# Waiting for the last four stores behind the closing barrier of the block

### What does this kernel compute?

```python
x = x + ffn(cond(x, zX, zY, zR), W1, b1, W2, b2, scale)

def cond(y, zX, zY, zR):                # batch, 1024, 512
    return zX * lap_x(y) + zY * lap_y(y) + zR * y * (1.0 - y)

def ffn(x, W1, b1, W2, b2, scale):
    lt = x[:, 1:17]
    even, odd = lt[:, ::2, :], lt[:, 1::2, :]
    m1 = (even[:, :4, :, None] * odd[:, :4, None, :]).reshape(B, 2048, 512)
    m2 = (even[:, 4:, :, None] * odd[:, 4:, None, :]).reshape(B, 512, 2048)
    h = einsum('bsd,hd->bsh', x, W1) + scale * einsum('bsd,bhd->bsh', x, m1) + b1
    h = gelu(h, approximate=False)
    return einsum('bsh,oh->bso', h, W2) + scale * einsum('bsh,boh->bso', h, m2) + b2
```

### Which lines change?

The block is no longer closed with the kernel's outer context. It gets an `ExitStack` of its own, which is closed explicitly after the last engine's part, and the four waits on `d_o[t]`, which ended SyncE's part of the block, are now issued on SyncE behind that close. They wait for the same values as before. No store, no computation and no other wait differs.

```diff
--- before.py
+++ after.py
@@ -227,7 +227,8 @@
                 return ph[i % 2 if lt else 2 + i % 2]
             return ph[i % 4 if lt else (i + 2) % 4]
 
-        block = ctx.enter_context(nc.Block())
+        program = ExitStack()
+        block = program.enter_context(nc.Block())
 
         @block.sync
         def _(e):
@@ -491,8 +492,6 @@
                         load_X(b + 2, 2)
             for t in range(4):
                 store_out(B - 1, 1, t)
-            for t in range(4):
-                e.wait_ge(d_o[t], 16 * 2 * B)
 
         @block.gpsimd
         def _(e):
@@ -1610,6 +1609,15 @@
             for t in range(4):
                 ev(B - 1, 1, t)
 
+        program.close()
+
+
+        def stored(e):
+            for t in range(4):
+                e.wait_ge(d_o[t], 16 * 2 * B)
+
+        stored(nc.sync)
+
 
 _INS = ["xT", "xs", "x", "xn", "pk", "w1", "w2", "b2"]
```

### What did one profiled run look like?

How to read it: one execution, slowest core, us unless ns; L and a number is a source line. 1 busy time by engine, 2 the same in 40 slices (tenths; PEclk the granted TensorE clock), 3 DMA queues, 4 the chain that set the end, 5 groups by cost and what they waited for, 6 DMA issues and landing times.

```text
span 1335.6 us, 17133 instructions
## 1 busy us (share of the span) xinstructions
PE 1330.8 (100%) x5904; PEld 1100.7 (82%) x5904; DVE 1034.6 (77%) x1775; ACT 795.1 (60%) x1376; POOL 256.5 (19%) x258
## 2 busy tenths in 40 slices
PE   9999999999999999999999999999999999999998
PEld 7888888888888888888888888888888888888887
DVE  8878799858897688976899668996689957665343
ACT  7644567645775556754677546675467754666442
POOL 1000122301232012320132201331022310232000
PEclk9999999999999999999999999999999999999999
DMA  7764388777777577876768667786767866776661
GB/s 245 194 155 151 80 206 213 202 214 204 185 207 200 184 213 198 208 192 200 206 189 221 181 219 191 194 218 182 222 177 215 209 183 200 162 193 162 173 196 48
DMA packets 140069, 253.51 MB, mean 190 GB/s; under 512 B 13648, under 2 KB 37456, under 8 KB 139984
## 3 DMA queue, kind: packets, MB, share of 16 engines
q1 hardware_dynamic: 121888, 200.91, 46.9%
q0 software_dynamic: 17520, 49.81, 22.2%
q10 hardware_dynamic: 576, 1.72, 0.4%
HBM read 189.34 MB, written 63.05 MB: 189 GB/s over the span
## 4 chain that ended last, share of the span: by engine, by line
PE 99%; DVE 0%; POOL 0%; issue 0%; DVEq 0%; POOLq 0%
PE po L640 17%; PE po L638 17%; PE po L639 17%; PE ph L624 15%; PE ph L626 15%; PE ph L622 15%; PE ph L603 1%; PE ph L632 0%; PE ph L665 0%; PE po L582 0%; PE po L696 0%; DVE xr L1348 0%; PE po L596 0%; PE ph L596 0%; PE po L588 0%; PE po L590 0%
## 5 line engine op out<-in xcount | busy, mean ns | idle before, releaser
L638 PE MATMUL po<-W2h,gh 128*128 128x512 f32 x1020 | 396.8, 389 | 0.0
L639 PE MATMUL po<-W2l,gh 128*128 128x512 f32 x1020 | 396.8, 389 | 0.0
L640 PE MATMUL po<-W2h,gl 128*128 128x512 f32 x1020 | 396.8, 389 | 0.0
L622 PE MATMUL ph<-yh,W1h 128*128 128x512 f32 x896 | 348.5, 389 | 0.0
L624 PE MATMUL ph<-yl,W1h 128*128 128x512 f32 x896 | 348.5, 389 | 0.0
L626 PE MATMUL ph<-yh,W1l 128*128 128x512 f32 x896 | 348.5, 389 | 0.0
L640 PEld LDWEIGHTS po<-W2h,gl 128*128 128x128 f32 x1020 | 191.5, 188 | 39.8
L639 PEld LDWEIGHTS po<-W2l,gh 128*128 128x128 f32 x1020 | 191.4, 188 | 39.8
L638 PEld LDWEIGHTS po<-W2h,gh 128*128 128x128 f32 x1020 | 191.4, 188 | 39.7
L622 PEld LDWEIGHTS ph<-yh,W1h 128*128 128x128 f32 x896 | 168.2, 188 | 35.0
L624 PEld LDWEIGHTS ph<-yl,W1h 128*128 128x128 f32 x896 | 168.2, 188 | 34.9
(11 more groups left out here) (123 smaller groups left out, 1370.9 us busy)
## 6 DMA issues: line engine op xcount, KB each, us to landing
W2s<-in_w_dram SPq DMA_DIRECT2D x124, 256.0 KB, 3.7
R<-in_w_dram POOLq DMA_DIRECT2D x62, 512.0 KB, 7.3
uv_scratch<-UVs SPq DMA_DIRECT2D x112, 256.0 KB, 4.3
UVs<-uv_scratch SPq DMA_DIRECT2D x112, 256.0 KB, 3.8
X<-in_xT_dram SPq DMA_DIRECT2D x56, 390.0 KB, 4.7
xr<-in_x_dram SPq DMA_DIRECT2D x16, 1024.0 KB, 5.5
xr<-in_b_dram POOLq DMA_DIRECT2D x16, 1024.0 KB, 10.7
out_dram<-xr SPq DMA_DIRECT2D x64, 256.0 KB, 2.1
```

The costliest lines, as they stand in the source:

```text
L622: e.matmul(bank[:, :], W1h[:, f, blk, wc], yh[:, q, c, :], start=first and c == 0, stop=False, skip_group_check=not first)
L638: e.matmul(po[t][:, :], gh[:, lt, st], W2h[:, k, :], start=i == 0 and lt == 0, stop=False)
L639: e.matmul(po[t][:, :], gh[:, lt, st], W2l[:, k, :], start=False, stop=False)
L640: return e.matmul(po[t][:, :], gl[:, lt, st], W2h[:, k, :], start=False, stop=i == NI - 1 and lt == 1)
```

### How long did it take before?

| what | value |
|---|---|
| time, median of 3 runs | 1337.73 us (1337.72 to 1338.11) |
| profiled execution: its own time | 1337.8 us |
| profiled execution: span of the trace | 1335.6 us |
| PE busy | 1330.8 us, 100% of the span |
| DVE busy | 1034.6 us, 77% |
| ACT busy | 795.1 us, 60% |
| POOL busy | 256.5 us, 19% |
| chain that ended last, by engine | PE 99% |

### What happened to the run time?

The kernel needs nearly the same time, 0.12% less.

| | before | after |
|---|---|---|
| time, median of 22 runs | 1337.86 us (1337.57 to 1338.38) | 1336.36 us (1335.94 to 1336.69) |
| ratio, 95% interval | | 0.9988 [0.9983, 0.9994] |
| profiled execution: time | 1337.8 us | 1336.57 us |
| profiled execution: span | 1335.6 us | 1335.3 us |
| profiled execution: time less span | 2.2 us | 1.27 us |

The kernel is faster by 1.50 us, 0.11%. Of this the span shows only a part: the time outside the span has shrunk as well. With the span that comes with each run, the time less the span (the remainder, in what follows) is 2.16 us in the median of 33 further runs of the kernel before (2.11 to 2.22), and 1.27 us in 22 runs after (1.22 to 1.32). The median spans are 1335.7 and 1335.1 us. The remainder may also hold a little time ahead of the first instruction, which no run isolates.

A forecast was written before the change was run, and what follows sets the result against it. The prediction took TensorE to bound nearly all of the span and the change to act only on the tail. Moving the end of the block beside the stores gave -0.8 us from 1337.73 us, so 1336.9 us, range 1336.5 to 1337.9 us.

The forecast's parts named there:

- TensorE bounds the kernel, and the change acts only behind its last matmul: Whole kernel: TensorE bounds nearly all of the span; only the tail changes, with evictions of 2.66 and issues of 2.30 us.
- The closing barrier, 0.8 us from the last landing to the end of the span, moves beside the flight of the stores: End of the block: branch, drain and barrier, serial behind the last store before, run beside the stores' flight; -0.8 us.
- SyncE's branch: SyncE's end of the block: branch at 1334.9 us before the change, forecast at about 1333.1 us after it.
- The same distances: SyncE's end of the block, spaced as before: branch at about 1333.1, drain at 1333.5, barrier behind it at 1333.9 us.
- the forecast ends of the span: Barrier's last semaphore at 1335.6 us before; after, SyncE's four waits for the stores end at about 1334.9 us.
- SyncE's drain might wait for the stores in flight, and the gain would be lost: SyncE's queue drain at the block's end: if it waited for stores in flight, the end would be at 1337.7 us.
- The code behind the barrier might have to be fetched, which would delay SyncE's waits: Behind the barrier: a 2.3 us fetch puts SyncE's waits at 1336.2, not 1334.8 us; time 1338.3 us, within 0.2%.
- The sum: the time falls by what the span saves: Whole time: -0.8 us, 0.06% of 1337.73 us, giving 1336.9 us, with the last store still last on the path.

### Why the prediction had the direction and the mechanism in the span right, and the size wrong

The prediction was 1336.9 us with a range of 1336.5 to 1337.9 us. The measured 1336.36 us lies below the range, and the gain is 1.50 us instead of 0.8 us.

- *TensorE bounds the kernel, and the change acts only behind its last matmul.* Right. The last four evictions still take 2.66 us together and the four issues 2.30 us.
- *The closing barrier, 0.8 us from the last landing to the end of the span, moves beside the flight of the stores.* Right in kind and size. From the first of the last evictions to the end of the span it was 5.6 us and is 4.85 us. The barrier's last semaphore on SyncE is at 1333.8 us, and the last wait is met at 1335.3 us. Three things in it were off without effect. SyncE's branch, which came 0.4 us ahead of its drain before, doesn't show in the trace after, and the drain begins at 1333.5 us, as soon as the last store is issued. The same distances from 1333.0 us give 1333.8 and not 1333.9 us for the end of the barrier. And the forecast ends of the span, 1335.6 and 1334.9 us, are 0.7 and not 0.8 us apart.
- *SyncE's drain might wait for the stores in flight, and the gain would be lost.* It doesn't: it took 137 ns with stores in flight, against 79 ns with none.
- *The code behind the barrier might have to be fetched, which would delay SyncE's waits.* No such delay lay on the path: the last wait is met 2.1 us after the issue of the last store begins (1332.71 to 1334.84 us before, 1333.14 to 1335.27 us after, at the full resolution of the trace).
- *The sum: the time falls by what the span saves.* This is the step that failed. It left the change of the time outside the span, 1337.8 - 1335.6 = 2.2 us, at nothing and gave no reason. That time is 2.16 us before and 1.27 us after, and these 0.89 us are the gain that was not forecast.

**The main cause.** Before, the waits for the stores held all engines at the barrier until 1335.6 us; after, the barrier lets them go at 1333.8 us and holds only SyncE back, until 1335.3 us. What the runs show is that the time behind the last instruction depends on the engine that comes last. With the four waits moved behind the barrier on one engine alone, the time less the span was 1.27 us where SyncE waited, 1.40 us on ScalarE, 1.51 us on TensorE and 1.78 us on GpSimd. With the waits on all five it was 1.79 us, GpSimd's figure. So each engine is taken to have a close of its own behind its last instruction, and the execution to end with the last of them.

By this account GpSimd set the end before the change. It left the barrier at 1335.5 us. In a kernel with met waits on every engine behind the same barrier, it showed nothing for some 0.4 us behind its release, and its close was 1.8 us: 1335.5 + 2.2 = 1337.7 us, against 1337.8 us measured for that execution, so 0.1 us is missing. The others would have been done earlier, each with the 0.1 us that it showed behind its release: SyncE at 1335.6 + 0.1 + 1.3 = 1337.0 us, ScalarE by the same sum at 1337.1 us, TensorE at 1337.2 us, and VectorE, whose close can't be above the 1.79 us of the run with all engines, by 1337.5 us. After the change GpSimd leaves at 1333.8 us and would be done at 1336.0 us, ahead of the measured end at 1336.57 us, so SyncE, held until 1335.3 us, ends the execution.

The change thus takes 0.75 us of barrier off the path, and 0.9 us by which the time behind the span falls when SyncE and not GpSimd ends the execution. Of these 0.9 us, 0.51 us are the difference of the two closes (1.78 less 1.27 us), which is measured; for the rest GpSimd's 0.4 us behind its release is the best candidate, read from one trace. Together the two terms are 1.65 us, and from the first of the last evictions to the end of the execution it was 7.78 us and is 6.12 us. The medians of the whole time say 1.50 us, as the median spans differ by 0.6 and not by 0.75 us; no run tells where that difference comes from.

Two more runs guard this account. With a pause of 2.4 us behind the barrier for all engines that had nothing to do with the stores (a reload of a small table), the time less the span was 1.77 us, so landing stores have no part in it. With the waits both ahead of the barrier and, already met, behind it on all engines, the time was 1338.00 us beside 1337.77 us (ratio 1.0001 [0.9992, 1.001]): the same code behind the barrier without any time beside the stores brought nothing.

The Trainium skill, "Runtime: NRT & Kernel Launch", section "The ~15µs preamble/postamble breakdown", lists stages that are put behind the kernel's own instructions, the first of them a wait until all engines are done. The runs fit that, in that the engine that ends last decides how much time follows. The page gives about 1.5 us for this stage and 1.5 us for the next. Here 1.27 to 2.16 us are measured outside the span in all, so either the measured time ends before these stages are over or they are shorter; no run shows which.

What stays open: what each engine does in its close and GpSimd in its 0.4 us, since the trace shows only two instruction fetches there, and where these came changed nothing; the 0.1 us that GpSimd's figures don't cover; and VectorE's own close, which was not measured alone.

### What carries over to other kernels?

A wait that only has to come before the end of the program can be put behind the last barrier, on the one engine with the shortest close (here SyncE or ScalarE, 1.3 to 1.4 us, and not GpSimd, 1.8 us), so that the barrier and the closes of all other engines run beside the last transfer. Even on the worst choice, GpSimd, the kernel took 1336.65 against 1337.81 us. When the end of a kernel is changed, don't treat the time less the span as a constant: in these runs it went with the engine that finished last, so it needs a term for each engine. The gain of 1.5 us, 0.1% here, comes once for each execution, from its end alone, so it should weigh more in a short kernel; that was not measured.

### What did the runs show of the hardware that was not expected?

The time less the span differs by the engine that waits last and is steady to about 0.1 us from run to run (SyncE 1.22 to 1.32 us, GpSimd 1.74 to 1.83 us), which is no more than the rounding of the spans to 0.1 us, while the time itself scatters by 0.75 us. After giving the release of the barrier, GpSimd started its next instruction only 0.37 us later, where the other engines took 0.10 to 0.14 us behind theirs.
